# Writing out the stretch between the last scores and the first expert, and sorting token entries by lower and higher expert

## The chip, the cores and the metric

One core of one Trainium2 chip runs the whole program. The metric is device time in microseconds of one execution, from three runs of the kernel. The engines are TensorE (PE, with its weight loads shown as PEld), VectorE (DVE), ScalarE (ACT), GpSimd (POOL) and SyncE (SP, which here only issues DMAs).

## What is computed

`x` is 8 batches of 1024 tokens with 128 features. An attention layer with a mask comes first, then a mixture of experts in which each token uses two of eight experts:

```
q, k, v = x_n @ W{q,k,v}.T + b        # 4 heads of 32; x_n = layernorm(x)
scores  = clip(q k^T / sqrt(32), -10, 10);  where adj == 0: -10
attn    = softmax(scores)             # over all 1024 keys
out     = (attn v) @ Wo.T + bo + x_n
x2      = x + (out - mean) * rsqrt(var + eps) * gamma + beta
y_n     = layernorm(x2)
top 2 of y_n @ Wg + bg, softmax over the two: weights w1, w2
result  = x2 + sum over the two experts e:  w_e * (gelu(y_n @ W1[e] + b1[e]) @ W2[e] + b2[e])
```

## The kernel before

**Attention.** A batch is worked in 16 units (8 key blocks by 2 query halves), `s` = 0 to 15 in the function `body(b, par)` that each engine has. In unit s PE makes scores (L415) of four heads, DVE clips and masks them in two operations (`clip`, L638), ACT takes the exponent (L500), and PE then makes context (L425) and denominators (L434) two units later. With a lag of 7 units PE transposes the context of a unit into the bank `ps_t` (`transpose_ctx`, L452) and, once in four units, the denominators (`transpose_den`, L443). With a lag of 8 DVE scales it by the reciprocals (`scale`, L660) and POOL adds it up into `ctx_n` (`accumulate`, L924). The other steps ride in the units as "pieces" (table `PIECES`): projections of the next batch, and of the batch before its output projection (`cT`, `wo`), two norms, the transpose `yT`, the gate; of the batch two before, the ranks. The norms are split: statistics on DVE (`stats_of`, L669, L672), the power -1/2 on POOL (`rstd`, L886 to L889), the scaling on ACT (`norm_of`, L546), gamma and the residual on POOL (`second_norm`, L935, L937). `res_beta` (L928) adds beta to the residual.

**Lists.** For each token `find_top` and `choose` (L716 to L730, DVE) find the first and second expert, `entries` (L739 to L742) the weights, `take_ranks` and `slots` (L752 to L761) a position in a list of that expert. There are two sets of lists: k = 0 holds each token under its best expert, k = 1 under its second best. POOL then writes the rows with indirect DMAs (`list_entries`, `sort_rows`, L1006), 16 for a batch: 8 tiles of tokens by two sets. `LISTING`, `LATE_LISTING` and `TAIL_LISTING` say in which unit. DVE's `take("wo", ...)` (L703) overwrites the rows of the batch two before, so it waits for all their listings (`listed[par]`).

**The order behind the last scores.** `bodies` runs `body` nine times. In the ninth, b = 8, there are no scores: what lags of batch 7 and the list work of batches 5 and 6 run through the same 16 units with the same orders, and ACT, DVE and POOL share each norm. Then come gate and ranks of batch 7, and DVE makes the table of tiles (L839 to L870) that says which expert each tile has (`table_ready`). POOL lists the k = 0 rows of batch 7 and waits for their landing (L991, L992). There the block ends: all engines meet at a barrier (recorded as L61).

**Experts.** `expert_phase` is a second block. It runs NT = 2 * TP tiles of 128 rows; TP = 71 tiles are enough for eight lists with partly filled last tiles (64 + 7). SP loads a tile's rows (`load_rows`, L1070), PE turns them (L1121), DVE copies the expert's W1 (L1177), PE multiplies up (L1129), ACT applies gelu (L1169), PE multiplies down (L1139), DVE mixes (L1196, L1201), POOL scatters (L1103). POOL's queue begins with the eight k = 1 listings of batch 7. Tiles of k = 0 write to `mid_scratch`, and those of k = 1 add to it and write the output, so the second pass starts when the first has landed.

Of the kernel before, what the change touches and what calls it, by code (L numbers as in the profile page):

```python
# [15 lines left out]
ALU = mybir.AluOpType  # L16
# [25 lines left out]
TP = B * N // P + EX - 1  # L42
# [10 lines left out]
TAIL_LISTING = {7: range(0, 6), 11: range(6, 7), 12: range(7, 8), 14: range(8, 2 * T)}  # L53
# [4 lines left out]
def attention_phase(nc, a, sorted_dram, blanked, expert_of, list_tile, ident, shared, weights, w_in):  # L58


    with ExitStack() as ctx:  # L61
# [6 lines left out]
        def sem(name):  # L68
            return ctx.enter_context(nc.semaphore(name))
# [39 lines left out]
        topf = sb("topf", [P, T, 2])  # L109
# [46 lines left out]
        top_ready = sem("top_ready")  # L156
        gap_ready, egap_ready, hot_ready = sem("gap_ready"), sem("egap_ready"), sem("hot_ready")
# [3 lines left out]
        table_in, table_ready, fill_ready = sem("table_in"), sem("table_ready"), sem("fill_ready")  # L161
# [23 lines left out]

        k_part0 = [c[:, :, :].rearrange("p t d -> p (t d)").bitcast(F32R) for c in ctx_n]
# [10 lines left out]
        def lagged(b, s, lag):  # L197

            return not (b == 0 and s < lag) and not (b == B and s >= lag)

        def bodies(body):

            for b in range(B + 1):
                body(b, b % 2)

        def runs(kind, b):
# [3 lines left out]
            return b < B - 1 if kind in NEXT else b > 0  # L210
# [20 lines left out]
        block = ctx.enter_context(nc.Block())  # L231
# [41 lines left out]
        @block.sync  # L273
        def _(sp):
# [51 lines left out]
            sp.wait_ge(first_blank, 16 * EX)  # L326


        @block.tensor
        def _(pe):  # L330
# [107 lines left out]
            def transpose_den(b, group):  # L438
                pe.wait_ge(den_taken, NG * b + group + 1)
                if not (b == 0 and group == 0):  # L440
                    pe.wait_ge(scaled, UNITS * b + GROUP * group)
                for t in range(4):
                    last = pe.transpose(ps_t[:, t * P:(t + 1) * P], den_sb[:, t * P:(t + 1) * P], ident[:, :])  # L443
                last.then_inc(denT_ready, 1)

            def transpose_ctx(b, u):
                pe.wait_ge(ctx_taken, UNITS * b + u + 1)
                pe.wait_ge(recip_ready, NG * b + u // GROUP + 1)
                if u % GROUP:
                    pe.wait_ge(scaled, UNITS * b + u)  # L450
                for t in range(4):
                    last = pe.transpose(ps_t[:, t * P:(t + 1) * P], ctx_sb[:, u % CRING, t * P:(t + 1) * P], ident[:, :])  # L452
                last.then_inc(ctxT_ready, 1)

            def body(b, par):
                for s in range(UNITS):
                    bb, u = before(b, s, 2)
                    if b < B:
                        scores(b, par, s, 0)
                        scores(b, par, s, 1)  # L460
# [27 lines left out]
            pe.wait_ge(place_ready, 1)  # L488
            bodies(body)
# [813 lines left out]
```

## Time and profile before

| | us |
|---|---|
| median of 3 runs | 956.52 (953.23 to 958.11) |
| the profiled execution | 955.87 |
| span of its trace | 953.8 |

| engine | busy us | share |
|---|---|---|
| PE | 844.4 | 89% |
| DVE | 724.6 | 76% |
| ACT | 633.8 | 66% |
| POOL | 603.2 | 63% |

The shares are averages over three stages with different limits. The 40 slices of the page are 23.8 us each. The page's chain of work that ended last goes back through PE's L1129 and L1139 in the expert stage and covers nothing of the attention, so for that part one reads stretches of the timeline. A row of the timeline is the start in us, the duration, the engine, the line, the operation and its tiles, and in brackets how long the engine had been idle and what ended that.

### The profile page before, as it was taken

The page shows a single profiled execution, that of the slowest core. Times are in us where ns is not written, and L with a number is a line of the kernel's source. Part 1 is how long each engine was busy: PE and PEld are TensorE (multiplying, and loading weights), DVE is VectorE, ACT ScalarE, POOL GpSimd, SP SyncE. Part 2 cuts the span into 40 slices and gives each one's busy share as a digit, 9 for nine tenths or more (in the row PEclk, how much of TensorE's full clock was granted, in tenths as well). Part 3 has the DMA queues.
Part 4 walks back from the last instruction along what each step waited for, and adds up shares of the span by engine and source line. Part 5 has one row for each costly group of instructions (what it writes and reads, how often), then busy time and mean ns, then how long its engine had stood idle before and what let it go on. Part 6 is the DMA issues. An engine that isn't in the chain of part 4 may idle for free. (4 is left out here: it accounts for less than half of the span.)

```text
span 953.8 us, 22623 instructions
## 1 busy us (share of the span) xinstructions
PE 844.4 (89%) x6326; PEld 565.5 (59%) x6326; DVE 724.6 (76%) x1901; ACT 633.8 (66%) x1298; POOL 603.2 (63%) x613
## 2 busy tenths in 40 slices
PE   4599999999999999999999998321999998999996
PEld 1244545445445445445445444221999998999996
DVE  4878888988988988989988986424667776666664
ACT  4397879878878878878878776020556565465653
POOL 4415557478778778778778677675545554455554
PEclk9799999999999999999999999555999999999999
DMA  9674234144144144144045005415553332433330
GB/s 282 146 155 99 68 73 109 42 110 122 59 112 122 58 117 122 51 120 123 26 117 133 19 32 151 135 46 136 121 129 110 109 106 62 111 102 106 99 107 25
DMA packets 94166, 97.06 MB, mean 102 GB/s; under 512 B 18751, under 2 KB 69578, under 8 KB 94048
## 3 DMA queue, kind: packets, MB, share of 16 engines
q1 hardware_dynamic: 82000, 70.63, 29.7%
q0 software_dynamic: 10176, 22.18, 7.1%
q10 hardware_dynamic: 1872, 2.82, 1.0%
q8 instruction: 56, 0.92, 0.4%
q14 instruction: 62, 0.51, 0.2%
HBM read 40.90 MB, written 25.98 MB: 70 GB/s over the span
## 5 line engine op out<-in xcount | busy, mean ns | idle before, releaser
L638 DVE SCALAR_TENSOR_TENSOR probs<-ps_s,cap 128x1024 f32<-128x1024 f32 x256 | 304.9, 1212 | 26.5 <-PE ps_s L415 26.0
L500 ACT ACTIVATE probs<-probs 128x1024 f32<-128x1024 f32 x256 | 261.0, 1053 | 19.7 <-DVE probs L638 19.2
L1169 ACT ACTIVATE hidT<-ps_h,b_now 128x128 f32<-128x128 f32 x568 | 162.0, 368 | 115.7 <-PE ps_h L1129 83.7
L924 POOL TENSOR_TENSOR ctx_n<-ctx_n,prod 128x512 f32<-128x512 f32 x112 | 144.2, 1288 | 73.5 <-DVE prod L660 72.8
L415 PE MATMUL ps_s<-q_stack,k_stack 128*128 128x512 f32 x512 | 158.7, 431 | 11.2 <-DMA k_stack<-ctx_n 6.8
L1129 PE MATMUL ps_h<-xT,w_now 128*128 128x128 f32 x1136 | 152.9, 278 | 5.2 <-DVE xT L1188 5.2
L1139 PE MATMUL ps_y<-probs,hidT 128*128 x1136 | 152.2, 277 | 0.1
L1129 PEld LDWEIGHTS ps_h<-xT,w_now 128*128 128x128 f32 x1136 | 140.6, 195 | 5.4 <-DVE xT L1188 5.4
L1139 PEld LDWEIGHTS ps_y<-probs,hidT 128*128 128x128 f32 x1136 | 139.1, 193 | 1.2 <-issue 0.6
L506 ACT ACTIVATE ctx_sb<-ps_c 128x512 f32<-128x512 f32 x128 | 75.7, 592 | 93.4 <-PE ps_c L425 92.2
L425 PE MATMUL ps_c<-probs,v_sb 128*32 128x512 f32 x1024 | 137.2, 608 | 0.0
L434 PE MATMUL ps_d<-probs,place 128*32 128x512 f32 x1024 | 133.6, 593 | 0.0
L1177 DVE COPY w_now<-probs 128x512 f32 x142 | 63.6, 448 | 74.6 <-issue 73.0
L1103 POOL DMA_INDIRECT out<-rows x71 | 75.8, 1068 | 65.8 <-DVE rows L1201 35.5
L1103 POOL DMA_INDIRECT mid_scratch<-rows x71 | 70.6, 994 | 66.0 <-DVE rows L1201 58.7
L452 PEld LDWEIGHTS ps_t<-ident,ctx_sb 128*128 128x128 f32 x512 | 56.4, 143 | 92.7 <-issue 46.6
L415 PEld LDWEIGHTS ps_s<-q_stack,k_stack 128*128 128x128 f32 x512 | 88.4, 192 | 35.1 <-issue 15.3
L660 DVE TENSOR_TENSOR prod<-ps_t,recip 128x512 f32<-128x512 f32 x112 | 76.3, 681 | 22.2 <-issue 16.9
L452 PE MATMUL ps_t<-ident,ctx_sb 128*128 128x128 f32 x512 | 84.4, 288 | 3.5 <-DVE prod L660 3.5
L1006 POOL DMA_INDIRECT sorted_scratch<-xy,slot x64 | 63.7, 995 | 25.1 <-issue 19.8
L434 PEld LDWEIGHTS ps_d<-probs,place 128*32 128x32 f32 x1024 | 33.4, 110 | 77.3 <-issue 74.3
L1006 POOL DMA_INDIRECT sorted_scratch<-xy,slot_sb x64 | 63.9, 998 | 16.8 <-issue 15.2
(144 smaller groups left out, 1035.9 us busy)
## 6 DMA issues: line engine op xcount, KB each, us to landing
q_stack<-part SPq DMA_DIRECT2D x256, 64.0 KB
k_stack<-part SPq DMA_DIRECT2D x224, 64.0 KB, 2.0
rows<-sorted_scratch SPq DMA_DIRECT2D x71, 129.0 KB
rows<-sorted_scratch SPq DMA_DIRECT2D x71, 65.0 KB
rows<-mid_scratch SPq DMA_DIRECT2D x71, 64.0 KB, 1.9
x_res<-x_dram SPq DMA_DIRECT2D x8, 512.0 KB
x_in<-x_dram SPq DMA_DIRECT2D x7, 512.0 KB, 4.2
probs<-adjT_dram ACTq DMA_DIRECT2D x4, 512.0 KB, 7.8
```

The lines of the kernel that those rows point to most:

```text
L415: last = pe.matmul(ps_s[hp][:, n, :], k_stack[par][:, h, j * P:(j + 1) * P], q_stack[par][:, h, half * NQ:(half + 1) * NQ], start=True, st ...
L425: last = pe.matmul(ps_c[DH * h:DH * (h + 1), :], v_sb[par][:, j, DH * h:DH * (h + 1)], probs[:, u % RING, h, :], start=True, stop=True, ti ...
L434: last = pe.matmul(ps_d[DH * h:DH * (h + 1), :], place[:, g_, :], probs[:, u % RING, h, :], start=(g_ == 0), stop=(g_ == GROUP - 1), tile_ ...
L452: last = pe.transpose(ps_t[:, t * P:(t + 1) * P], ctx_sb[:, u % CRING, t * P:(t + 1) * P], ident[:, :])
L500: act.activation(buf, buf, ACT.Exp).then_inc(probs_ready, 1)
L638: dve.scalar_tensor_tensor(out=probs[:, u % RING, 2 * hp:2 * hp + 2, :], in0=ps_s[hp][:, :, :], scalar=-CLIP, in1=c, op0=ALU.max, op1=ALU. ...
L924: pool.tensor_tensor(dst, dst, prod[:, u % 2, :, :], ALU.add).then_inc(summed, 1)
L1006: return pool.indirect_dma_start(out=sorted_dram[k][:, :], out_offset=bass.IndirectOffsetOnAxis(ap=slot[:, t, k:k + 1], axis=0), in_=rows[ ...
L1103: pool.indirect_dma_start(out=dst[:, :], out_offset=bass.IndirectOffsetOnAxis(ap=place[k][:, r, :], axis=0), in_=x2[:, r, :], in_offset=No ...
L1129: last = pe.matmul(ps_h[n % 2][m // 2][:, m % 2 * P:m % 2 * P + P], w1_now[:, n % 2, m * P:(m + 1) * P], xT[:, n % 2, :], start=True, stop ...
L1139: last = pe.matmul(ps_y[n % 2][:, 0:D], hidT[:, n % 2, m, :], w2[:, bass.ds(e, 1), m, :], start=(m == 0), stop=(m == HB - 1))
L1169: act.activation(hidT[:, n % 2, m, :], ps_h[n % 2][m // 2][:, m % 2 * P:m % 2 * P + P], ACT.Gelu, bias=b1_now[:, n % 4, m:m + 1]).then_inc ...
```

## The change

- Behind batch 7's scores, each engine gets an order of its own in a function `finish`, in place of the ninth `body`.
- In it, the transposes of units 10 to 15 and of the last denominators go to five places (four halves of the score banks, and `ps_t`) instead of `ps_t` alone.
- The four norms of batch 7 run on DVE (`last_stats`, `last_norm`), with only the power -1/2 on POOL.
- Listings of batch 5 are all issued in body 7, units 7 to 15 (`LAST_LISTING`), and `res_beta(7)` in its unit 15. Listings of batch 6 stand in POOL's `finish`, between and behind the four powers.
- The k = 0 list set holds each token under the lower of its two experts, k = 1 under the higher. That takes seven more short DVE operations a batch: four in `choose`, three in `entries`. Seven lists can be filled in each set, so TP is 70.
- Both phases stand in one block. The barrier is gone. SP instead of POOL waits for the landing of the listings, then for `table_ready`; PE and DVE wait for `table_ready`.

The diff, cut to its core (the three functions `finish` are PE's, DVE's and POOL's, in this order; ACT's does its copies and exponents in the order in which they come ready):

```diff
-TP = B * N // P + EX - 1
+TP = B * N // P + EX - 2
...
-TAIL_LISTING = {7: range(0, 6), 11: range(6, 7), 12: range(7, 8), 14: range(8, 2 * T)}
+LAST_LISTING = {7: (0, 1), 8: (2, 3), 9: (4, 5), 10: (6, 7), 11: (8, 9), 12: (10,), 13: (11,), 14: (12, 13), 15: (14, 15)}
...
+            sp.wait_ge(listed[0], 16 * 2 * T * (B // 2))
+            sp.wait_ge(listed[1], 16 * (2 * T * (B // 2) - T))
...
+            def finish():
...
+                context(b, b % 2, 14)
+                denominators(b, 14)
+                transpose_ctx(b, 9)
+                last_piece(0)
+                context(b, b % 2, 15)
+                denominators(b, 15)
+                pe.wait_ge(clipped, SLOTS * B)
+                for u in (10, 11):
+                    transpose_ctx(b, u, tail_bank(u))
+                last_piece(1)
+                transpose_den(b, 3, spare_banks[2])
+                last_piece(2)
+                transpose_ctx(b, 12, tail_bank(12))
+                transpose_ctx(b, 13, ps_t, 4)
+                spare_free(B, 3)
+                ranks(B - 2)
+                for u in (14, 15):
+                    transpose_ctx(b, u, tail_bank(u), 4)
+                for s in (8, 9, 14, 15):
+                    last_piece(s)
+                piece("gate", 0, b, b % 2)
+                pe.wait_ge(gate_taken, B + 1)
+                ranks(b)
...
+                for k, lower_or_higher in enumerate((ALU.min, ALU.max)):
+                    ins = dve.tensor_tensor(expert_f[:, :, k], topf[:, :, 0], topf[:, :, 1], lower_or_higher)
+                for k, order in enumerate((ALU.is_lt, ALU.is_gt)):
+                    ins = dve.tensor_tensor(low_is[k][:, :], topf[:, :, 0], topf[:, :, 1], order)
+                step(ins)
...
-                step(dve.tensor_scalar(second_w, egap[:, :], 1.0, None, ALU.add))
-                step(dve.reciprocal(first_w, second_w))
-                dve.tensor_tensor(second_w, egap[:, :], first_w, ALU.mult)
+                for k in range(2):
+                    dve.tensor_tensor(part_w[k][:, :], egap[:, :], low_is[k][:, :], ALU.max)
+                step(dve.tensor_scalar(weight_w[:, :], egap[:, :], 1.0, None, ALU.add))
+                step(dve.reciprocal(weight_w[:, :], weight_w[:, :]))
+                dve.tensor_tensor(first_w, part_w[0][:, :], weight_w[:, :], ALU.mult)
+                dve.tensor_tensor(second_w, part_w[1][:, :], weight_w[:, :], ALU.mult)
...
+            def finish():
...
+                rescale(8)
+                take("gate", 0, B - 2, 1 - par)
+                rescale(9)
+                find_top(B - 2)
+                rescale(10)
+                rescale(11)
+                choose(B - 2)
+                invert(b, 3, spare_banks[2])
+                take("wo", 0, b, par)
+                rescale(12)
+                rescale(13)
+                dve.wait_ge(wo_taken, 2 * b + 1)
+                last_stats("g", 0)
+                take("rank", 0, B - 2, 1 - par)
+                rescale(14)
+                rescale(15)
+                slots(B - 2, 1 - par)
+                entries(B - 2, 1 - par)
+                last_norm("g", 0, 1)
+                last_stats("y", 0)
+                take("wo", 1, b, par)
+                dve.wait_ge(wo_taken, 2 * b + 2)
+                last_stats("g", 1)
+                last_norm("y", 0, 2)
+                last_norm("g", 1, 3)
+                last_stats("y", 1)
+                last_norm("y", 1, 4)
...
+            def finish():
...
+                for u in (8, 9, 10, 11, 12):
+                    accumulate(b, par, u)
+                root("g", 0, 1)
+                for u in (13, 14, 15):
+                    accumulate(b, par, u)
+                root("y", 0, 2)
+                for n in range(0, 3):
+                    list_entries(B - 2, 1 - par, n)
+                root("g", 1, 3)
+                for n in range(3, 5):
+                    list_entries(B - 2, 1 - par, n)
+                root("y", 1, 4)
+                for n in range(5, 2 * T):
+                    list_entries(B - 2, 1 - par, n)
```

`last_stats` is four statistics, four aggregations and one small addition of eps, `root` one power on 128x4, and `last_norm` four subtract-and-multiply operations on 128x128 and, for the kind "g", two operations on 128x512 (gamma, residual).

## Rows read from the trace of the kernel before

**Rows 1.** Busy us by stretch: length, PE, PEld, DVE, ACT, POOL, clock, DMA.
```profile
582.00:662.00 80.00, 24.76 (x154) 18.00 (x153) 31.62 (x144) 12.96 (x28) 53.47 (x57) 0.60 0.38 112
662.00:954.00 292.00, 275.98 (x2414) 273.97 (x2414) 190.65 (x706) 163.25 (x569) 152.70 (x149) 0.97 0.37 100
```

**Rows 2.** Timeline of PE in the expert stage, one tile and the next.
```profile
678.08 0.27 PE L1121 MATMUL ps_xT<-ident,rows 128*128 128x128 f32 x1
...
679.97 0.27 PE L1121 MATMUL ps_xT<-ident,rows 128*128 128x128 f32 x1
```

**Rows 3.** Timeline, all engines, behind the last scores to the first norm.
```profile
588.85 0.66 PE L452 MATMUL ps_t<-ident,ctx_sb 128*128 128x128 f32 x4
...
590.21 0.08 DVE L723 MATCH_VALUE_LOAD topi<-top,logit 128x8 f32 x1
...
592.12 0.68 DVE L660 TENSOR_TENSOR prod<-ps_t,recip 128x512 f32<-128x512 f32 x1
...
593.10 0.97 POOL L1006 DMA_INDIRECT sorted_scratch<-xy,slot  x1 [0.30 <-issue]
...
599.54 0.69 DVE L703 TENSOR_TENSOR xy<-ps_x,xn_bo 128x512 f32<-128x512 f32 x1 [5.37 <-DMA sorted_scratch<-xy,slot]
...
600.29 0.30 PE L397 MATMUL ps_x<-hot,earlier 128*128 128x144 bf16 x1 [6.71 <-DVE xy L703]
...
600.92 1.09 PE L452 MATMUL ps_t<-ident,ctx_sb 128*128 128x128 f32 x4
...
603.12 0.86 DVE L669 BATCH_NORM_STATS2 st<-xy 128x6 f32<-128x128 f32 x4
...
605.41 1.04 POOL L888 TENSOR_TENSOR rs_g<-rs_g,minus_half 128x4 f32<-128x4 f32 x1
```

**Rows 4.** Timeline, all engines, from the tiles' table to the expert stage.
```profile
647.74 0.97 POOL L1006 DMA_INDIRECT sorted_scratch<-xy,slot  x1 [2.29 <-issue]
...
651.63 0.31 DVE L870 TENSOR_TENSOR full<-xn 128x142 int32<-128x142 f32 x1
...
655.40 0.97 POOL L1006 DMA_INDIRECT sorted_scratch<-xy,slot  x1 [0.30 <-issue]
659.99 0.97 POOL L1006 DMA_INDIRECT sorted_scratch<-xy,slot  x1 [3.61 <-POOLq L61]
```

**Rows 5.** Timeline of batch 4's body, all engines, units 3 to 7.
```profile
390.91 0.69 DVE L703 TENSOR_TENSOR xy<-ps_x,xn_bo 128x512 f32<-128x512 f32 x1 [1.12 <-DMA sorted_scratch<-xy,slot_sb]
...
404.57 1.10 POOL L937 TENSOR_TENSOR xy<-xy,x_res 128x512 f32<-128x512 f32 x1
...
404.80 0.90 DVE L741 TENSOR_TENSOR xy<-egap,xy 128x8 f32<-128x8 f32 x1
...
406.52 0.63 PE L443 MATMUL ps_t<-ident,den_sb 128*128 128x128 f32 x4 [0.80 <-DVE prod L660]
```

**Rows 6.** Timeline, all engines, from batch 7's gate to its first listing.
```profile
634.65 3.58 PE L389 MATMUL ps_x<-w_g,ynT 128*128 128x8 f32 x16 [0.69 <-ACT ynT L542]
...
641.58 0.17 DVE L741 TENSOR_TENSOR xy<-egap,xy 128x8 f32<-128x8 f32 x1
...
643.21 0.17 DVE L760 CAST slot<-slot_f 128x16 int32<-128x16 f32 x1
...
644.48 0.97 POOL L1006 DMA_INDIRECT sorted_scratch<-xy,slot  x1 [3.31 <-issue]
```

**Rows 7.** Timeline of batch 7's body, all engines, units 12 to 14.
```profile
568.25 1.29 POOL L924 TENSOR_TENSOR ctx_n<-ctx_n,prod 128x512 f32<-128x512 f32 x1 [0.64 <-DVE prod L660]
...
570.12 1.09 POOL L935 TENSOR_TENSOR xy<-xy,gamma 128x512 f32<-128x512 f32 x1 [0.57 <-ACT xy L546]
...
574.10 0.24 POOL L886 TENSOR_SCALAR off_y<-mv_y 128x4 f32<-128x4 f32 x1 [0.47 <-DVE mv_y L672]
...
576.70 1.65 ACT L546 ACTIVATE xy<-xy,off_y,rs_y 128x128 f32<-128x128 f32 x4
```

**Rows 8.** DMA issues, 570 to 665 us; last number: us to landing.
```profile
sorted_scratch<-xy,slot POOLq DMA_INDIRECT x21, 3.0
```

More of the change, by code:

```diff
@@ L197, in lagged @@
         def lagged(b, s, lag):
-            return not (b == 0 and s < lag) and not (b == B and s >= lag)
+            return not (b == 0 and s < lag)
         def bodies(body):
-            for b in range(B + 1):
+            for b in range(B):
                 body(b, b % 2)
@@ L488, in _, with last_piece, scalar @@
             pe.wait_ge(place_ready, 1)
-            bodies(body)
-            piece("gate", 0, B - 1, (B - 1) % 2)
-            pe.wait_ge(gate_taken, B + 1)
-            ranks(B - 1)
-        @block.scalar
-        def _(act):
+            def finish():
+                b = B - 1
+                def last_piece(s):
+                    kind, half = PIECES[s]
+                    spare_free(B, s)
+                    m = of_batch(kind, B)
+                    piece(kind, half, m, m % 2)
+                context(b, b % 2, 14)
[21 more added lines that the diff above has]
+                ranks(b)
+            bodies(body)
+            finish()
+        def scalar(act):
             def probabilities(b, u, pair):
@@ L607, in _ @@
             bodies(body)
-            take("yT", 1, B - 1)
+            take("yT", 1, B - 2)
+            take_context(B - 1, 14)
+            take_context(B - 1, 15)
+            take_den(B - 1, 3)
+            take("cT", 0, B - 1)
+            gap_exp(B - 2)
+            take("cT", 1, B - 1)
+            for half in range(2):
+                take("yT", half, B - 1)
             gap_exp(B - 1)
@@ L829, in _, with rows_of, last_stats @@
             dve.wait_ge(late_in, 16 * len(CONST_LATE))
+            def rows_of(kind, half):
+                return (yn if kind == "g" else x2)[(B - 1) % 2][:, halves(half), :]
+            def last_stats(kind, half):
+                name, t = stats_at[kind, half]
+                src, part_of = rows_of(kind, half), st[:, halves(next(turns) % 2), :]
+                for n in range(T // 2):
+                    ins = dve.bn_stats(part_of[:, n, :], src[:, n, :])
+                step(ins)
+                for n in range(T // 2):
+                    ins = dve.bn_aggr(mv[name][:, t, :][:, n, :], part_of[:, n, :])
+                step(ins)
+                dve.tensor_scalar(rs[name][:, t], mv[name][:, t, :][:, :, 1], EPS, None, ALU.add).then_inc(var_ready, 1)
@@ L965, in body @@
                             rstd_in("y1", b - 1)
+                    if b == B - 1 and s == 15:
+                        res_beta(b)
                     if b + 1 < B:
```

160 lines of the change are left out of this document (105 added, 55 removed).

## The prediction, made before the changed kernel ran

> **What bounds the kernel now.** I read the stages first [rows 1]: from 582 to 662 us PE works 24.8 of 80 us at a mean granted clock of 0.60, and from 662 us on it works 276 of 292 us. So the expert stage is bound by PE, and each tile of it costs the distance of two transposes, 1.89 us [rows 2]. The stretch between is bound by waiting. Then I followed that stretch in the timeline. PE has an idle hole of 6.7 us in it because DVE's output projection of the first half waited 5.37 us for a listing that POOL had issued at 593.10 [rows 3]. Later POOL begins batch 7's listings at 644.48 after an idle 3.31 us, ends them at 656.37, and the expert stage begins at 659.99, behind the block's barrier, while the table of tiles was ready at 651.94 [rows 4, 6]. So at the end of this stretch not the table but POOL's last listings, their landing and the barrier are late. In the attention bodies PE is nearly always busy, but the waits that it has there show where DVE is late: in batch 4's unit 7 PE idled 0.80 us for DVE's `scale` [rows 5].
>
> **The change, part by part.** The sum stands against the profiled execution, 955.87 us, which is 0.65 below the median of the runs shown. A part that a body costs is paid in six batches (0 to 5 in bodies 2 to 7; batch 6's is in `finish` and batch 7's behind it).
>
> *The two tiles less.* 2 x 1.89 = 3.8 us [rows 2]. Between 3.5 and 4: both passes run at this pace. The narrower table costs or saves DVE nothing here, since it isn't the late one.
>
> *The lists by lower and higher expert.* `choose` gets four short DVE operations and a wait, `entries` three more. A short operation of two SBUF inputs takes 0.17 us when nothing is in its way [rows 6]; issued one behind another they overlap, so I charge 0.5 us and 0.4 us. In unit 2 `choose` is followed by a DVE wait of 1.12 us for a listing's landing [rows 5], which hides it in bodies 3 to 6; if that cover were gone it would cost 0.5. `entries` in unit 6 has no cover: the same stretch ends in PE's wait of 0.80 for DVE [rows 5]. I take 0.35 a batch exposed, so 2.0 us in all. The lower bound is 0. The upper one is 1.0 a batch, 6 us: the operation in L741 took 0.90 beside POOL's addition that ran from 404.57 to 405.67, and 0.17 alone [rows 5, 6], so one more meeting of this kind costs 0.73. The skewed lists change how many rows each expert has and not how many rows or tiles there are; I cost them at nothing, since SP's loads keep ahead of PE.
>
> *Batch 5's listings packed into body 7, units 7 to 15.* A listing holds POOL 0.97 + 0.30 = 1.27 us [rows 3]. Two of them now stand in unit 11, ahead of `accumulate` and `second_norm` of unit 12. POOL had 0.64 + 0.57 = 1.21 us of idle time there [rows 7], so `second_norm` ends 2.54 - 1.21 = 1.3 us later and DVE's statistics of it with it. One more listing, with 0.47 idle behind it [rows 7], makes the power of that norm 1.3 + 1.27 - 0.47 = 2.1 us late, and ACT's norm (576.70 [rows 7]) waits for it ahead of the exponents of unit 14. Behind ACT stand PE's contexts 14 and 15, the last ones. So body 7 ends 2.0 us later. Bounds: 0 (ACT had slack that the rows don't show) to 4 (the listing of unit 13 and `res_beta` count too). What it buys: DVE's wait for these listings at 599.54 is gone, as they are issued before the weights' load.
>
> *The written-out stretch, in the time of before.* Transposes and scales of units 10 and 11 from 588.85 [rows 3], 0.66 and 0.7 each with waits: 591.7. `choose` took 592.12 - 590.21 = 1.9 [rows 3], with the addition 2.4: 594.1. Reciprocal 0.6, `take wo` 0.69: 595.4, where before it ended at 600.23 [rows 3]. Two scales 1.4, statistics (0.86 and aggregation and eps, 1.7): 598.5. POOL takes the power (1.04 [rows 3]) and the addition of unit 13 (1.29 [rows 7]), so DVE's scale of 15 ends at 601.6. `slots` 1.0, `entries` 2.0 (blocked by POOL's last addition until 603.5): 604.6. The four small normalising operations have no row; at the statistics' pace they take 0.9, at least 0.4; with two operations of 0.7: 606.9. Statistics 608.6, `take wo` 609.3, statistics 611.0. POOL meanwhile takes the second power and three listings, 1.1 + 3.8, and only then, at 613.5, the third power: this is the new wait, and DVE's next norm starts at 614.7 instead of 611.9. That norm 2.3, statistics 1.7, fourth power 1.1: 619.8. From there two chains run. DVE and PE: norm 0.9, transposes 1.1, copy 0.6, gate 3.6 [rows 6], then as before from the gate's end at 638.23 to the slots at 643.38 [rows 6], 5.2, and 0.9 for the new operations: slots at 632.2, and the table 8.6 later, at 641. POOL: eleven more listings of 1.27, so until 633.9; then batch 7's eight, which took 644.48 to 656.37 = 11.9 with a gap of 2.29 in them [rows 4]: until 645.8. POOL's chain is late, by 5 us over the table. Landing: a listing lands 3.0 us after its issue [rows 8], so 658.4 before, and the expert stage began 1.6 later; I take 1.1 of that as the barrier, so that 2.5 remain after the last listing's end: the first expert rows are asked for at 648.3 instead of 660.0. That is 11.7 us less. With the chain's small items each 30% off either way it is 8 to 15.
>
> *The clock in it.* PE's granted clock is at its lower level, 1.2 GHz, where four transposes take 1.09 us instead of 0.66, and the first such row stands right behind the 6.7 us hole [rows 3]. I leave the lower level in the sum. If it stayed at 2.4 GHz, the gate, in its half, would save 1.8 us, but that lies beside POOL's listings; 1.5 us ahead of the fourth power would count. The Trainium skill, TensorE: Matmul & The Clock Gate, "What's actually happening", says that the gate's default is the throttled state and activity releases it. The granted clock here agrees; by that rule the filled hole would keep the clock longer, and the sum would be 1.5 us lower.
>
> *The sum.* 955.87 - 11.7 - 3.8 + 2.0 + 2.0 = 944.4 us.
>
> **The rivals.**
>
> *B, more than forecast.* The gap of 2.29 us among the last listings has no cause in the profile but that the blank rows of eight experts are issued from ACT and SP at that time. If it doesn't come back, and body 7 loses nothing and the short operations half of what I charge: 944.4 - 2.3 - 2.0 - 1.0 = 939.1 us. For it: POOL's gaps in body 7 of 3 us and less elsewhere. Against: the blanks are still issued then.
>
> *C, slower: the meeting of DVE and POOL.* The seven new operations read two SBUF inputs or stand in a chain with such. If each one meets a POOL operation as L741 does [rows 5], a batch pays up to 7 x 0.73 = 5.1 us. Without the 2.0 for them the sum gains 13.5 us over six batches, so the change is slower from 2.2 us a batch on, three meetings, if DVE has no slack; with four meetings it is 942.4 + 6 x 2.9 = 960 us. Against: in `choose` POOL is mostly idle, and one long POOL operation can block only one of several that follow in 0.2 us steps. The Trainium skill, SBUF — State Buffer, "SBUF: two separate sides", says that an operation of DVE with two SBUF inputs and one of GpSimd that reads SBUF exclude each other for a whole instruction. The rows agree, 0.90 against 0.17, and this rule is what speaks against the change.
>
> *D, no difference: the chain is not shortened.* POOL's listings of batch 6 are held up by the four powers, each of which waits for DVE. If DVE's chain takes as long as before in all, batch 7's listings begin as at 644.48, and only the barrier, 1.1, and the tiles, 3.8, are saved against 4.0 of costs: 955.0 us. For it: DVE takes over work of ACT and POOL, four norms of 0.9 and four operations of 0.7. Against: it would need 12 us more than the rows give.
>
> **How the numbers follow.** Forecast 0.60, B 0.21, C 0.06, D 0.13. The forecast's own range is 938 to 952: the stretch 8 to 15, body costs together 0 to 8, not all at their ends. To leave no more than 2 in 10 outside, the range goes from 937.5 to 953. A measurement of this kernel can tell some 0.5% (4.8 us) from no change, so faster means under 951: nearly all of the forecast and B, 0.80. Same: D and the forecast's upper edge, 0.13. Slower: C and a bit, 0.07.
>
> **What would show it.** The first expert transpose should come 8 us earlier in all (11.7 less 4.0), and the last one 11.5. In body 7 ACT's norm of unit 14 starts 2 us late. DVE's L703 of batch 7 has no wait for a DMA. POOL's listings run without idle time from the fourth power to the last of the eight, and SP's wait ends with their landing, not with the table. L741's successor shows whether more operations meet POOL's. Wrong would be: a table later than the listings, PE idle in bodies 2 to 6 grown by over 1 us each, or a tile pace other than 1.89 us.

## The result, and the profile after

| | before | after |
|---|---|---|
| median, us | 956.11 (4 runs) | 942.35 (4 runs, 940.22 to 944.76) |
| ratio | | 0.986, 95% interval 0.9837 to 0.9883 |
| profiled execution, its span | 955.87, 953.8 | 944.76, 942.9 |

The ratio with its interval is taken over all the runs and need not be the quotient of the two medians; so it is below too. The two traces differ by 10.9 us of span, the medians by 13.8: the profiled execution of the changed kernel was its slowest. All lengths below are differences of rows of the traces, and "a body" runs from the first clip of a batch to the first clip of the next.

| stretch | before | after | forecast of the difference |
|---|---|---|---|
| up to the first clip | 34.0 | 35.7 | 0 |
| bodies 0 to 6 | 482.9 | 484.7 | +1.7 |
| body 7, to the end of its last clip | 65.1 | 68.4 | +2.3 |
| from there to the first expert rows asked for | 78.0 | 66.5 | -11.7 |
| to the first expert transpose | 2.2 | 2.8 | 0 |
| first to last expert transpose | 279.2 | 272.7 | -3.8 |
| the rest | 12.3 | 12.1 | 0 |

The stretches of the changed kernel, in the view that groups busy time by window (length, PE, PEld, DVE, ACT, POOL, granted clock, DMA), answer to [rows 1]:

```profile
588.80:655.30 66.50, 22.15 (x154) 16.72 (x154) 40.51 (x182) 6.94 (x13) 45.60 (x42) 0.63 0.41 125
658.00:943.00 285.00, 271.88 (x2380) 270.01 (x2380) 188.00 (x696) 160.97 (x561) 149.07 (x144) 0.97 0.37 101
```

The written-out stretch is 66.5 us long in place of 78.0, with nearly the same PE work in it (22.2 us, 24.8 before) and a clock that is still low on average. DVE has 40.5 us in it where before it had 31.6 in the 80 us of [rows 1]: it took over the norms. A tile costs what it did [rows 2]:

```profile
677.45 0.27 PE L1264 MATMUL ps_xT<-ident,rows 128*128 128x128 f32 x1
...
679.34 0.27 PE L1264 MATMUL ps_xT<-ident,rows 128*128 128x128 f32 x1
```

The timeline of all engines behind the last scores answers to [rows 3]. The last clip ends at 588.8 here, at 582.0 before:

```profile
601.36 0.63 DVE L746 TENSOR_TENSOR xy<-ps_x,xn_bo 128x512 f32<-128x512 f32 x1
...
602.49 0.23 PE L406 MATMUL ps_x<-hot,earlier 128*128 128x144 bf16 x1
...
602.84 1.07 PE L461 MATMUL ps_s<-ident,ctx_sb 128*128 128x128 f32 x8
...
610.51 1.08 PE L382 MATMUL ps_x<-ident,ctx_n 128*128 128x128 f32 x4 [6.61 <-POOL ctx_n L1038]
...
612.38 2.05 PE L387 MATMUL ps_x<-w_o,ynT 128*128 128x128 f32 x8 [0.78 <-ACT ynT L577]
...
615.37 1.02 POOL L1114 TENSOR_TENSOR rs_gy<-rs_gy,minus_half 128x4 f32<-128x4 f32 x1 [5.00 <-DVE rs_gy L891]
...
620.33 1.05 POOL L1114 TENSOR_TENSOR rs_gy<-rs_gy,minus_half 128x4 f32<-128x4 f32 x1
621.42 1.29 DVE L898 TENSOR_SCALAR xy<-xy,mv_gy,rs_gy 128x128 f32<-128x128 f32 x4 [2.96 <-POOL rs_gy L1114]
...
625.78 1.04 POOL L1114 TENSOR_TENSOR rs_y<-rs_y,minus_half 128x4 f32<-128x4 f32 x1 [1.50 <-DVE rs_y L891]
```

DVE's first output projection (L746) starts 12.6 us behind the last clip, without a wait for a DMA; before it was 17.6, with one of 5.37 [rows 3]. The third power (620.33) stands behind three listings, and DVE idles 2.96 us for it. PE's ranks and the transposes around them run at the higher level of the clock (2.4 GHz; eight transposes in 1.07 us). PE then idles until 610.51, for POOL's additions, and its next four take 1.08: the lower level, 1.2 GHz. From the fourth power to the expert stage, against [rows 4, 6]:

```profile
639.19 0.43 DVE L812 CAST xy<-slot_f 128x8 int32<-128x8 f32 x1
...
639.92 0.97 POOL L1151 DMA_INDIRECT sorted_scratch<-xy,slot_sb  x1 [0.31 <-issue]
...
641.19 1.48 POOL L1151 DMA_INDIRECT sorted_scratch<-xy,slot  x1 [0.30 <-issue]
...
644.03 0.97 POOL L1151 DMA_INDIRECT sorted_scratch<-xy,slot  x1 [1.35 <-issue]
...
647.91 0.30 DVE L985 TENSOR_TENSOR full<-xn 128x140 int32<-128x140 f32 x1
...
651.81 0.97 POOL L1151 DMA_INDIRECT sorted_scratch<-xy,slot  x1 [0.30 <-issue]
...
655.31 2.00 SPq L1214 DMA_DIRECT2D rows<-sorted_scratch  x2
```

POOL goes from the last listing of batch 6 (639.92) to the first of batch 7 with 0.30 us between, as between any two. The table of tiles is ready at 648.2, and SP asks for the first rows at 655.31, 2.53 us after the last of the eight k = 0 listings has ended (652.78): the listings are late, by 7 us.

The table is not all that DVE owes the listings, though: the eight also need its slots, which are ready when L812 ends. Before, POOL idled until they came and then took 1.02 us (the slots end at 643.46, the first of the eight starts at 644.48 [rows 6]):

```profile
643.29 0.17 DVE L761 CAST xy<-slot_f 128x8 int32<-128x8 f32 x1
```

Now they end at 639.62, so with the same 1.02 the eight could have begun at 640.64, and they began at 641.19. At this place POOL is the later of the two by only 0.55 us.

In the bodies, the timeline of all engines in units 3 to 6 of batch 4's body, against [rows 5]:

```profile
320.13 0.97 POOL L1151 DMA_INDIRECT sorted_scratch<-xy,slot  x1 [0.30 <-issue]
320.17 1.21 DVE L681 SCALAR_TENSOR_TENSOR probs<-ps_s,cap 128x1024 f32<-128x1024 f32 x1
...
323.95 0.69 DVE L746 TENSOR_TENSOR xy<-ps_x,xn_bo 128x512 f32<-128x512 f32 x1 [2.11 <-DMA sorted_scratch<-xy,slot]
...
326.40 1.22 DVE L681 SCALAR_TENSOR_TENSOR probs<-ps_s,cap 128x1024 f32<-128x1024 f32 x1
...
337.31 0.35 DVE L788 TENSOR_TENSOR part_w<-egap,low_is 128x8 f32<-128x8 f32 x2
...
338.01 0.74 DVE L791 TENSOR_TENSOR xy<-part_w,weight_w 128x8 f32<-128x8 f32 x1
```

and unit 3 of batch 5's body, the same view:

```profile
392.45 0.98 POOL L1151 DMA_INDIRECT sorted_scratch<-xy,slot_sb  x1 [0.31 <-issue]
392.49 1.21 DVE L681 SCALAR_TENSOR_TENSOR probs<-ps_s,cap 128x1024 f32<-128x1024 f32 x1
...
394.87 0.69 DVE L746 TENSOR_TENSOR xy<-ps_x,xn_bo 128x512 f32<-128x512 f32 x1 [0.70 <-DMA sorted_scratch<-xy,slot_sb]
...
397.31 1.22 DVE L681 SCALAR_TENSOR_TENSOR probs<-ps_s,cap 128x1024 f32<-128x1024 f32 x1
```

Unit 3 lasts 326.40 - 320.17 = 6.2 us in batch 4's body and 4.8 in batch 5's. Up to DVE's L746 the two are alike to 0.05 us. Then DVE waits 2.11 us in one and 0.70 in the other for the landing of POOL's last listing. The operation that met POOL before (0.90 [rows 5]) is now L791 with 0.74, and only that one of seven.

Units 12 to 14 of body 7, all engines, against [rows 7]:

```profile
578.28 1.09 POOL L1055 TENSOR_TENSOR xy<-xy,x_res 128x512 f32<-128x512 f32 x1
...
579.40 0.87 DVE L712 BATCH_NORM_STATS2 st<-xy 128x6 f32<-128x128 f32 x4 [1.04 <-POOL xy L1055]
...
583.90 1.65 ACT L584 ACTIVATE xy<-xy,off_y,rs_y 128x128 f32<-128x128 f32 x4 [0.95 <-POOL off_y L1003]
```

DVE's statistics waited 1.04 us for the second norm (L1055) and ACT's norm 0.95 for POOL.

### The profile page after: what moved, and what is told of

It reads as the page before. It is cut to its first block and busy times, and to the rows that moved or that the text cites. A ratio compares the mean times of both kernels' runs of the same rounds, so it can differ in the third digit from the quotient of the medians.

```text
span 942.9 us, 22512 instructions
## 1 busy us (share of the span) xinstructions
PE 839.1 (89%) x6292; PEld 560.2 (59%) x6292; DVE 733.6 (78%) x1971; ACT 625.2 (66%) x1274; POOL 597.8 (63%) x599
## 5 line engine op out<-in xcount | busy, mean ns | idle before, releaser
L538 ACT ACTIVATE probs<-probs 128x1024 f32<-128x1024 f32 x256 | 260.9, 1053 | 21.1 <-DVE probs L681 20.6
L1312 ACT ACTIVATE hidT<-ps_h,b_now 128x128 f32<-128x128 f32 x560 | 159.7, 368 | 111.6 <-PE ps_h L1272 80.7
L1272 PE MATMUL ps_h<-xT,w_now 128*128 128x128 f32 x1120 | 150.6, 278 | 3.7 <-DVE xT L1330 3.7
L1282 PE MATMUL ps_y<-probs,hidT 128*128 x1120 | 150.1, 277 | 0.1
L1272 PEld LDWEIGHTS ps_h<-xT,w_now 128*128 128x128 f32 x1120 | 138.6, 195 | 4.0 <-DVE xT L1330 3.9
L1319 DVE COPY w_now<-probs 128x512 f32 x140 | 62.5, 447 | 67.0 <-issue 65.5
L461 PEld LDWEIGHTS ps_t<-ident,ctx_sb 128*128 128x128 f32 x492 | 53.0, 140 | 87.5 <-ACT ctx_sb L544 45.7
L703 DVE TENSOR_TENSOR prod<-ps_t,recip 128x512 f32<-128x512 f32 x107 | 72.8, 680 | 16.1 <-issue 14.1
L461 PE MATMUL ps_t<-ident,ctx_sb 128*128 128x128 f32 x492 | 79.4, 284 | 0.0
L1151 POOL DMA_INDIRECT sorted_scratch<-xy,slot_sb x64 | 64.2, 1003 | 16.5 <-issue 14.8
```

Source lines behind the costliest of these rows:

```text
L461: last = pe.transpose(bank[:, t * P:(t + 1) * P], ctx_sb[:, u % CRING, t * P:(t + 1) * P], ident[:, :])
L538: act.activation(buf, buf, ACT.Exp).then_inc(probs_ready, 1)
L1151: return pool.indirect_dma_start(out=sorted_dram[k][:, :], out_offset=bass.IndirectOffsetOnAxis(ap=slot[:, t, k:k + 1], axis=0), in_=rows[ ...
L1272: last = pe.matmul(ps_h[n % 2][m // 2][:, m % 2 * P:m % 2 * P + P], w1_now[:, n % 2, m * P:(m + 1) * P], xT[:, n % 2, :], start=True, stop ...
L1282: last = pe.matmul(ps_y[n % 2][:, 0:D], hidT[:, n % 2, m, :], w2[:, bass.ds(e, 1), m, :], start=(m == 0), stop=(m == HB - 1))
L1312: act.activation(hidT[:, n % 2, m, :], ps_h[n % 2][m // 2][:, m % 2 * P:m % 2 * P + P], ACT.Gelu, bias=b1_now[:, n % 4, m:m + 1]).then_inc ...
```

## The experiments

Each was run beside the kernel before. Its median stood at 955.8, 955.8 and 956.3 us in the three groups, and I give each kernel's own median and its ratio to the kernel before. The groups are runs 1 to 4, 5 to 8 and 9 to 12. The changed kernel itself ran in the first alone, so against it the later ones are compared by their ratios and by their traces.

**1. The changed kernel again.**

> The changed kernel once more, as the reference for the others of this chip. 942.4 us again, within 2. In the trace the first expert rows are asked for 66.5 us behind the end of the last clip, where the kernel before took 78.0.

943.6 us (0.9855, 0.9822 to 0.9888). The stretch behind the last clip takes 66.7 us. Its four runs scatter by 3.7 us (940.7 to 944.4), the kernel before's 15 by 4.8 (954.4 to 959.2), so where the difference of two variants is small, I go by their traces.

**2. One block alone, on the kernel before.**

```diff
-            pool.wait_ge(listed[0], 16 * 2 * T * (B // 2))
-            pool.wait_ge(listed[1], 16 * (2 * T * (B // 2) - T))
...
+            sp.wait_ge(listed[0], 16 * 2 * T * (B // 2))
+            sp.wait_ge(listed[1], 16 * (2 * T * (B // 2) - T))
...
-        @block.gpsimd
-        def _(pool):
+        def gpsimd(pool):
```

> The kernel before with one part of the change alone: both phases in one block, SP waiting for the landing of the listings. My theory (POOL's listings and their landing set the end of the stretch, the barrier comes on top): the eight listings run as before, the first rows are asked for 1.1 us earlier, 955.0 us. The rival (the barrier itself is what the change takes away, with what the engines prepare behind it, such as the first W1 copies and registers): 3.6 us earlier, about 952.5 us.

953.03 us (0.9966, 0.995 to 0.9982). In the trace POOL's eight listings lie where they did (62.4 to 74.4 us behind the last clip, before 62.5 to 74.4), and the first rows are asked for at 76.9 in place of 78.0: the barrier is worth 1.1 us. The timeline of SP and POOL there (the second row is SP's first load of expert rows):

```profile
657.51 0.97 POOL L1002 DMA_INDIRECT sorted_scratch<-xy,slot  x1 [0.30 <-issue]
...
659.73 0.37 SPq L1065 DMA_DIRECT2D rows<-sorted_scratch  x1
```

The k = 1 listings now follow at the usual 1.27 us, with no wait between, and nobody is waiting for them. The median fell by 2.8 us, which lies nearer to the rival's 952.5 than to the 955.0 of my theory, while the rows show 1.1 us and the profiled execution (955.85 us) was among its slowest. What the rest is, no row shows, so 1.1 us is what the barrier costs in the trace, and the rival is not excluded.

**3. The lists undone, 71 tiles.**

```diff
-TP = B * N // P + EX - 2
+TP = B * N // P + EX - 1
...
-                for k, lower_or_higher in enumerate((ALU.min, ALU.max)):
-                    ins = dve.tensor_tensor(expert_f[:, :, k], topf[:, :, 0], topf[:, :, 1], lower_or_higher)
-                for k, order in enumerate((ALU.is_lt, ALU.is_gt)):
-                    ins = dve.tensor_tensor(low_is[k][:, :], topf[:, :, 0], topf[:, :, 1], order)
-                step(ins)
```

(and `entries` as in the kernel before)

> The changed kernel with the lists undone: k = 0 lists the best expert and k = 1 the second, without the seven short DVE operations, and so with 71 tiles in each pass. My theory: two tiles more cost 3.8 us, the short operations give back 2.0 in bodies 2 to 7 and about 0.5 behind them, so 1.5 us slower than the changed kernel, 943.9. Batches 2 to 7 get 0.35 us shorter each in the trace. The rival (the operations meet POOL's and cost 1 us a batch or more): 6 us come back, so 2 us faster than the changed kernel or more, 940.

945.74 us (0.9898, 0.9864 to 0.9932), 2.1 us over the changed kernel of the same group, with intervals that overlap: the lists and the two tiles together gain some 2, where 3.8 alone was to be had. Bodies 0 to 6 take 482.9 us, as before (482.9, and 483.5 in run 2). In the seven traces with the short operations and the old places of the listings they take 484.7, 485.0, 489.2, 486.4, 485.0, 485.7 and 486.0, in the mean 486.0. So the operations cost 3 us there, and not evenly. Unit 2 got 0.4 longer (4.66 to 5.09 in batch 2's body), unit 6 only 0.07 (4.30 to 4.37). Unit 3 of bodies 3 to 6, mostly 5.3 before, fell to some 4.8 in most bodies and rose to 6.2 or more in the others. Body 7 takes 66.3 without the operations, 1.2 more than before, all of it in unit 13 (4.10 to 5.26), where DVE idles as in the changed kernel:

```profile
573.40 0.87 DVE L712 BATCH_NORM_STATS2 st<-xy 128x6 f32<-128x128 f32 x4 [1.06 <-POOL xy L1047]
```

**4. 71 tiles, all else as changed.** Only the line of `TP` is as before.

> The changed kernel with 71 tiles in each pass and all else as it is. The two tiles cost 3.8 us if every tile costs its 1.89 us of PE: 946.2. The expert stage of the changed kernel was 6.4 us shorter from the first transpose to the last, though, 2.6 more than two tiles. If the skewed lists made these 2.6, they stay gone here (946.2); if they come from the even number of 140 tiles against the ring of 12 row buffers, they come back: 948.8.

949.69 us (0.9915, 0.9883 to 0.9948), with runs from 943.7 to 952.8; in its trace all four bodies 3 to 6 have the long unit 3. The expert stage is clearer: from the first to the last transpose 278.4 us here, 277.6 in run 3, 279.2 before and 279.5 in run 2, against 272.3 to 274.4 in five of six traces with 140 tiles (271.4 in the sixth). The mean difference is 5.7. Two tiles make 3.8 of it; of the rest 1.4 lies in the few longer gaps (behind the first tiles, and between the passes, where it takes 6.2 to 8.3 us in all these kernels). Runs 9 to 12 fit in: 275.0, 273.1 and 272.6 with 140 tiles, 279.4 with 142. My two reasons would give 276.5 and 279.1 here. The skewed lists do not make the stage shorter at an equal number of tiles: 278.4 here with them, 277.6 in run 3 without. 278.4 lies nearer to the second reason, but the scatter is as large as the difference, and the cause stays open.

**5. Batch 6's listings ahead of the powers.**

```diff
-                root("y", 0, 2)
                 for n in range(0, 3):
                     list_entries(B - 2, 1 - par, n)
+                root("y", 0, 2)
                 root("g", 1, 3)
-                for n in range(3, 5):
+                for n in range(3, 6):
                     list_entries(B - 2, 1 - par, n)
                 root("y", 1, 4)
-                for n in range(5, 2 * T):
+                for n in range(6, 2 * T):
```

> The changed kernel with three of batch 6's listings moved ahead of the second power in POOL's queue (where the changed kernel's trace has POOL idle for 5.0 us), so that the second and third power follow each other, and three more ahead of the fourth. My theory (POOL's listings are the chain that is late): the listings end 4 us earlier, and with them the first expert rows: 938.4 us. The rival (DVE's chain of norms to the table is late, and POOL only looks busy): DVE's wait of 2.96 us for the third power goes too, but the gain would be at most 3 us and POOL would idle ahead of batch 7's listings; the trace tells the two apart there.

940.79 us (0.9858, 0.9828 to 0.9888). Its median is 2.8 us below run 1's, but its ratio is the same as run 1's 0.9855, so here only the trace tells; run 10 gives this edit a clear time. Behind the last clip the first rows are asked for after 63.5 us, 3.0 to 3.2 less than in the changed kernel. The timeline of POOL and DVE at batch 7's first listings:

```profile
635.79 0.97 POOL L1151 DMA_INDIRECT sorted_scratch<-xy,slot_sb  x1 [0.30 <-issue]
...
636.35 0.42 DVE L812 CAST xy<-slot_f 128x8 int32<-128x8 f32 x1
...
637.79 0.97 POOL L1151 DMA_INDIRECT sorted_scratch<-xy,slot  x1 [1.02 <-issue]
...
641.05 0.97 POOL L1151 DMA_INDIRECT sorted_scratch<-xy,slot  x1 [2.29 <-issue]
```

POOL has 1.02 us of idle time ahead of them: it waits for the slots, which end at 636.77, as its own last listing of batch 6 does (636.76). So both things that the rival named have come: a gain of about 3 us, and POOL idle ahead of the listings. Two chains moved in this run. POOL's listings of batch 6 end 4.1 us earlier behind the last clip (48.0 in place of 52.1), and DVE's slots 2.8 earlier (48.0 in place of 50.8), since the wait for the third power is gone. With POOL's chain alone moved and the slots where they were, the eight could have started 0.55 us earlier; they started 3.4 earlier. The changed kernel is thus held by two chains of nearly equal length, POOL's by 0.55 us the longer, and this run shortened both.

**6. The powers ahead of all listings.**

```diff
                 root("y", 0, 2)
-                for n in range(0, 3):
-                    list_entries(B - 2, 1 - par, n)
                 root("g", 1, 3)
-                for n in range(3, 5):
-                    list_entries(B - 2, 1 - par, n)
                 root("y", 1, 4)
-                for n in range(5, 2 * T):
+                for n in range(0, 2 * T):
                     list_entries(B - 2, 1 - par, n)
```

> The changed kernel with all four powers ahead of batch 6's listings in POOL's queue. DVE's waits for the third and fourth power go, 2.96 + 1.16 us in the changed kernel's trace, so its table is ready 3 to 4 us earlier. My theory (POOL's chain is late): the sixteen listings begin behind the fourth power, at about 622 us in place of 616.7, so all is 3 us later in spite of the earlier table: 945 us. The rival (DVE's chain is late): 3 us faster, 939.

947.25 us (0.9909, 0.988 to 0.9937), with a median 3.7 over run 1's. DVE's table is ready 56.5 us behind the last clip, 2.8 earlier than in run 1, and yet the first rows are asked for 6.3 later, at 73.0, since the eight listings run from 56.8 to 70.3 (52.4 to 64.2 in run 1). The sign is as expected and the size larger: the first of the eight starts 4.4 us later, and the second 4.9 us behind it in place of 3.0. The slots end at 48.1, earlier than in run 1 by 2.7 us, nearly as in run 5. An earlier table and earlier slots with a later start are what only a late POOL explains.

**7. No listing in units 11 and 12 of body 7.**

```diff
-LAST_LISTING = {7: (0, 1), 8: (2, 3), 9: (4, 5), 10: (6, 7), 11: (8, 9), 12: (10,), 13: (11,), 14: (12, 13), 15: (14, 15)}
+LAST_LISTING = {7: (0, 1), 8: (2, 3, 4), 9: (5, 6), 10: (7, 8), 13: (9,), 14: (10, 11, 12), 15: (13, 14, 15)}
```

> The changed kernel with no listing in units 11 and 12 of body 7, the two units with the first power and the second norm on POOL; the three of them go to units 8, 14 and 15. Body 7 was 3.3 us longer in the changed kernel than before. My theory (the listings ahead of the second norm make it late, and DVE's statistics and ACT's norm wait for it): the body gets 2 to 2.5 us shorter and the whole 2 us faster, 940.3. The rival (body 7 is longer for other reasons, such as the short DVE operations): no change in it.

945.28 us (0.9893, 0.9865 to 0.9921), not faster. Unit 13 is back at 4.10 us and body 7 at 65.6 (66.8 in run 1), so the second norm did wait for the listings; the gain is 1.2 us, not 2 to 2.5. But the first rows come 68.7 us behind the last clip in place of 66.5. The first power starts 18.3 us behind it in place of 16.5: the listings pushed to units 14 and 15 make POOL late, and what the body gained is given back behind it.

**8. Runs 5 and 7 together.**

> The moved listings of batch 6 and the spread ones of batch 5 together. If both theories hold and the parts add up: 942.4 - 4.0 - 2.0 = 936.4 us. If the listings of unit 14 and 15 in body 7 make POOL late behind it, the second gain shrinks to nothing: 938.4.

940.25 us (0.9834, 0.9807 to 0.9861): no further gain, the second of the two cases. Body 7 takes 65.6, the stretch behind it 65.4, against 68.4 and 63.5 in run 5; 1.6 of the 2.8 in body 7 are unit 7 at a low clock in run 5's trace (explained below) and not the listings.

**9. The late landings.** Why does unit 3 take 4.8 or 6.2 us? The view of the DMA queues, once for the long wait in batch 4's body (320.1 to 324 us) and once for the short one in batch 5's (392.4 to 395 us), has the same 80 packets of the last listing:

```profile
q0 software_dynamic: 80, 0.20, 15.2%
q8 instruction: 1, 0.02, 2.3%
```

```profile
q0 software_dynamic: 80, 0.20, 22.1%
```

and in the long one a 16 KB packet of the queue "q8 instruction" on top, which starts 1.2 us behind the listing's issue and takes 1.46 us, some as long as the landing is late. I read this for all 40 such waits (bodies 3 to 6 of ten traces: before, after and runs 1 to 8). In the 12 that last 3.8 to 4.0 us, such a packet starts 1.2 to 1.9 us behind the issue. Among the 28 that last 2.4 to 3.1 there is none there: it comes earlier or not at all, and in the two without the short operations where it came at 0.8 the wait is 2.9 and 3.1. All 12 long ones are in kernels with the short operations, 12 of 28. How the short operations bring the packet to that place is not shown. In three of the twelve (body 3 of runs 4 and 6, body 5 of run 5) the granted clock fell behind PE's wait, to 0.72 to 0.83 in unit 4, and units 3 to 6 together took 20.5 to 20.6 us; in the other nine the clock stayed at 1.00 there and they took some 19.3, against 17.8 with a short wait. So I moved the last listing one place ahead, which takes the wait away and not the packet:

```diff
-LISTING = {7: (0,), 8: (1, 2), 9: (3, 4), 10: (5, 6), 14: (7,), 15: (8, 9)}
-LATE_LISTING = {0: (10, 11), 1: (12, 13), 2: (14, 15)}
+LISTING = {7: (0,), 8: (1, 2), 9: (3, 4), 10: (5, 6), 11: (7,), 14: (8,), 15: (9, 10)}
+LATE_LISTING = {0: (11, 12), 1: (13, 14), 2: (15,)}
```

> The changed kernel with the last listing of each batch issued one place (1.27 us) earlier: one listing goes to unit 11, and the others move up. In bodies 3 to 6 DVE waits in unit 3 for the landing of the last one; it took 2.4 to 2.9 us in most bodies, but 3.8 to 4.0 in 12 of the 28 bodies of the runs with the seven short operations, each time with a 16 KB packet of the instruction queue starting 1.2 to 1.9 us behind its issue. My theory (that wait is what makes these kernels scatter by some us, and the landing is what ends it): unit 3 takes 4.4 us in place of 4.8, and 4.9 in place of 6.2 where a packet meets the landing; 3 us faster than the changed kernel, 940. The rival (DVE is late there in any case, by the four short operations of choose): unit 3 stays at 4.8.

940.33 us (0.9832, 0.9819 to 0.9845), runs from 939.8 to 942.6. Unit 3 takes 4.34 us in every one of the four bodies, and bodies 0 to 6 together 480.9. The timeline of DVE in batch 5's unit 3:

```profile
388.71 1.21 DVE L681 SCALAR_TENSOR_TENSOR probs<-ps_s,cap 128x1024 f32<-128x1024 f32 x1
389.84 0.55 DVE L688 RECIPROCAL recip<-ps_t 128x64 f32<-128x64 f32 x1
390.31 0.63 DVE L746 TENSOR_TENSOR xy<-ps_x,xn_bo 128x512 f32<-128x512 f32 x1
```

L746 follows the reciprocal with no idle time. That is the short wait, which is gone. The late landing did not come up: in none of the sixteen bodies 3 to 6 of runs 9 to 12 does a 16 KB packet start 1.2 to 1.9 us behind the listing's issue. L746 starts 2.9 us behind that issue here, and a landing at 3.9 would still hold it up by about 1 us (an estimate from these two numbers). The time is 2 to 3 us under the changed kernel's by ratio and by median, and the intervals touch; bodies 0 to 6 are 3.8 us shorter than in the changed kernel's trace and 4.1 than in run 1's.

**10. The same and run 5's edit.**

> The same, and batch 6's listings moved ahead of the second power as in the run before this one with that edit. If the two gains lie in different stretches they add up: 940.8 - 3 = 937.8 us.

935.72 us (0.9782, 0.9768 to 0.9797; 934.5 to 937.1), 4.6 under run 9 of the same group. The first rows are asked for 63.5 us behind the last clip in place of 66.9. The two gains lie in different stretches and add up. This is the fastest version: 2.2% under the kernel before, where the change itself brought 1.4%.

**11. The same with run 7's edit too.**

> The same, and no listing in units 11 and 12 of body 7. What unit 13 of body 7 gains (1.2 us) was given back behind the last scores in the two runs with this edit (1.9 to 2.2 us more there). So no further gain: 937.5 us, within 1.

936.31 us (0.9792, 0.9778 to 0.9807): no gain, as expected, at 1.2 us under the number given.

**12. Run 9's edit on the kernel before.**

> The kernel before with the last listing of each batch one place earlier and nothing else. Its unit 3 takes 5.25 us in bodies 3 to 6 without a meeting. My theory: it falls to 4.4 there, 3.5 us in four bodies, and behind the last scores DVE's wait for the listings (5.37 us) gets 1.3 shorter: 951 us. The rival (the wait is covered by something else): 956.

951.57 us (0.9938, 0.992 to 0.9956). Unit 3 falls to 4.34 in bodies 3 to 6, and bodies 0 to 6 from 482.9 to 479.0. DVE's wait behind the last scores is 4.05 in place of 5.37 us, the 1.3 that one listing is long. Its runs scatter by 4.6 us, as those of the kernel before do (4.2), so in this kernel the wait is not what makes them scatter.

## Why the prediction was right, and where it was not

*The total.* 944.4 was forecast and 942.35 measured, with 944.76 in the profiled execution. That the sum over the two traces meets so well is in part luck. The expert stage gave 2.7 us more than forecast, and the start up to the first clip (+1.7), body 7 (+1.0) and the step to the first expert transpose (+0.6) took it back. The start lies between 33.6 and 35.7 us in all fourteen traces and is 34.3 in run 1, the same kernel, so its 1.7 is scatter. So of the signs named, the first expert transpose came 4.1 us earlier, not 8, and the last 10.7, not 11.5. A sign of being wrong came up in one body of five: PE idled 3.5 us in body 4 in place of 2.0 (in run 4, 0.7 to 1.5 us more in each of bodies 3 to 6), and it leads to the step that failed, below.

*The written-out stretch.* Forecast 11.7 us less, measured 11.5, and nearly each step of the chain with it. Measured from the last clip's end: L746 at 12.6 (12.7 by the sum), DVE's wait for the third power 2.96 (2.8), fourth power's end 38.0 (37.8), end of the eight listings 64.0 (63.8), first rows 2.5 later (2.5). That POOL's chain is the late one in the changed kernel is read from its trace, by 0.55 us at the first of the eight, and run 6 shows it from one side: earlier slots and table, and a later start. Run 5 does not tell the chains apart, since it shortened both. The walk had POOL's queue end its listings of batch 6 at 51.9 and the slots at 50.2 (52.1 and 50.8 measured), but compared the listings with the table only, by 5 us, and left out the 1.02 us between slots and first listing [rows 6]; by its own numbers POOL led by 1.0 us there, so DVE was never far from late. How the 11.5 us are shared among the spare banks, the norms on DVE and the packed listings is not tested one by one; only the barrier has a run, and 1.1 us is its trace. The gap behind the first of the eight listings came back (2.83 us from the first to the second, 1.27 else), so this part of rival B fell. It has come in all fourteen traces, with 2.8 to 4.9 us from the first to the second, and its cause stays open.

*The clock.* I left PE at the lower level in this stretch. The rows show the higher one up to the last context transposes (1.00 granted from 597 to 604 us) and the lower one behind PE's idle time of 6.61 us (0.50 from 612.5 to 634 us). The Trainium skill (TensorE: Matmul & The Clock Gate, "What's actually happening") says that activity releases the throttled state, which is the default. The trace agrees: with the old hole filled the clock stayed up, to the next hole. The 1.5 us that would have counted did not come, since the second output projection and `yT` ran at 2.05 and 1.09 us.

*The two tiles.* 3.8 at an unchanged 1.89 us a tile; the stage got 5.7 shorter. The term was sized too small: of the 1.9 more, 1.4 are in the gaps at the start and between the passes, which I left as they were.

*The short operations: the step that failed.* The term was 2.0 us for six batches. Measured were 3 us for bodies 2 to 6 (1.8 in the profiled execution) and 0.5 more in body 7 (66.8 in run 1, 66.3 in run 3), and the reasons were misplaced. I put all of it on `entries` in unit 6, which costs 0.07. `choose` makes unit 2 longer by 0.4 to 0.5, and the wait for the listing's landing hides that, as forecast (units 2 and 3 of batch 5's body together: 9.9 us before, 4.65 + 5.25, and 10.0 after, 5.17 + 4.82). What I had not seen is that the landing itself is no fixed time. The prediction took it as a cover of 1.12 us; it is a wait with two lengths, and with the short operations the longer one occurs in 12 of 28 bodies, 1.4 us each, and 2.7 where the clock fell as well. Rival C, the meeting of DVE and POOL for more of the operations, did not happen: there is one meeting a batch as before, of 0.74 us, and L791 ends with POOL's addition (338.75 and 338.73). The Trainium skill, SBUF — State Buffer, "SBUF: two separate sides", says that a DVE operation with two SBUF inputs and a GpSimd operation that reads SBUF exclude each other, and that the one that starts second waits for the whole of the other. This row agrees.

*Body 7.* Forecast 2.0 us for the packed listings and 0.35 for `entries`, measured 3.3 together in the profiled execution, 1.7 in run 1. The listings alone cost 1.2 (run 3), so that term was sized too large. The first half of the chain is right: the second norm was late, DVE idled 1.04 us (1.3 forecast), and unit 13 grew by 1.2. The second half is wrong: ACT's norm waited, but unit 14 did not grow (3.65 in both kernels; 5.29 only in run 6, where PE had idled 1.67 us and the clock was 0.64). The rest is `choose` with 0.4, and in some executions 1.6 us in unit 7, which the view by windows explains, here for units 6, 7 (first part) and 8 of the changed kernel and of run 1:

```profile
547.20:551.60 4.40, 2.72 (x18) 1.01 (x8) 4.33 (x12) 3.53 (x6) 3.43 (x3) 1.00 0.00 0
551.60:555.50 3.90, 3.71 (x20) 1.12 (x20) 2.76 (x4) 0.88 (x2) 3.30 (x3) 0.56 0.10 34
557.60:561.70 4.10, 4.10 (x36) 2.00 (x32) 4.00 (x13) 2.99 (x4) 0.50 (x1) 1.00 0.08 28
```

```profile
546.03:550.40 4.37, 2.73 (x18) 1.02 (x8) 4.30 (x12) 3.53 (x7) 3.43 (x3) 1.00 0.00 0
550.40:554.00 3.60, 3.38 (x27) 1.72 (x28) 2.74 (x4) 1.69 (x3) 2.99 (x3) 1.00 0.12 40
554.80:558.80 4.00, 4.00 (x32) 1.92 (x28) 3.90 (x12) 2.99 (x4) 1.82 (x2) 1.00 0.20 68
```

In the profiled execution the granted clock of that stretch is 0.56, and unit 7 takes 5.99 us; in run 1 it is 1.00, and the unit takes 4.36. Ahead of both PE idled 1.5 us for DVE's `scale`, and 1.38 in the kernel before, where the clock stayed up and the unit took 4.01. So the short operations cost 0.35 here, and the other 1.6 come with the clock. It is not theirs: in run 12, which has none of them, PE idled 1.39 us at this place, the clock fell, and unit 7 took 5.6.

*Rival D* (no difference) fell: batch 7's listings ended 64.0 us behind the last clip, not at the 74.4 of before. Of its reason, POOL held up by the powers, a part was there: POOL idled 5.00 and 1.50 us for DVE ahead of the second and the fourth. At the third it was the other way round, DVE waited 2.96 us for POOL.

## What to carry to other kernels

A stretch without a bound engine can be forecast by walking both queues, DVE's and POOL's, operation by operation from rows; the walk also says which queue is late and what is late next. Compare the two at the point where one needs the other (here the slots), not only at the end: a lead of 5 us over the table hid one of 0.55 us over the slots. An experiment that shortens both chains at once does not say which was late. A wait that ends with a DMA's landing is not a cover of known length: give it its issue one place earlier before one counts on it, even where it looks hidden, which brought 2 to 3 us on the changed kernel and 4.7 on the kernel before. Listing work that is pushed back out of a body has to be paid behind it where the same engine is late.

## What the runs showed of the hardware

A 16 KB packet of an instruction queue, 0.9 to 1.5 us long, that starts among the last packets of an indirect DMA goes with a landing 1.4 us later: 12 of 12 late landings had one, and 28 of 28 others had none there. This is seen together, not tried by taking the packet away. It adds 1.4 us at each place where an engine waits for such a landing. And TensorE's granted clock fell towards 1.2 GHz in body 7 behind an idle gap of 1.46 us in one execution (0.56 in that stretch), and stayed at 2.4 GHz behind a gap of 1.45 in another (1.00). In the first the same three groups of matmuls, 20 in all, take 0.90, 1.94 and 1.58 us, in the second 0.63, 1.07 and 1.04, and the unit is 1.6 us longer.
